# Last head group of a decoder's second attention: additions on VectorE, two calls of sums, low parts sooner on GpSimd

**Trace summary.** The page is one execution under the profiler, slowest core; times in us unless marked ns, Lnnn a source line. Parts: engine busy times, 40 slices in busy tenths (PEclk is TensorE's granted clock), DMA queues, the critical chain, the costliest instruction groups (busy, mean ns, idle before and its releaser), DMA issues.

```text
span 242.8 us, 3602 instructions; the slowest of 8 cores (240.7 to 242.8 us)
## 1 busy us (share of the span) xinstructions
PE 233.0 (96%) x1194; PEld 146.3 (60%) x1194; DVE 184.1 (76%) x261; ACT 144.2 (59%) x267; POOL 143.7 (59%) x155
## 2 busy tenths in 40 slices
PE   7999999999999989999999999999999999999990
PEld 7778878745444435447788887553543454468850
DVE  2569999978589899976761478957589898667864
ACT  4645642276598787852962351686677677616632
POOL 2079995059198951868990164059489806818263
PEclk9999999999999999999999999999999999999998
DMA  6998799572982050589068299773000000000004
GB/s 147 319 314 278 166 207 205 120 167 46 241 241 45 0 175 3 173 205 305 14 141 183 65 207 214 167 158 41 3 4 1 1 5 0 0 0 5 0 0 173
DMA packets 12196, 28.76 MB, mean 118 GB/s; under 512 B 4370, under 2 KB 4626, under 8 KB 11282
## 3 DMA queue, kind: packets, MB, share of 16 engines
q1 hardware_dynamic: 12178, 28.54, 45.7%
HBM read 14.70 MB, written 1.05 MB: 65 GB/s over the span
## 4 chain that ended last, share of the span: by engine, by line
PE 74%; DMA 8%; DVE 7%; ACT 4%; issue 3%; SPq 2%; POOL 1%; POOLq 0%; DVEq 0%
PE g L1447 14%; PE x L1335 11%; PE o_acc L1361 11%; PE g L1315 9%; PE g L1278 9%; PE x L1413 7%; PE s_acc L1377 5%; DMA q_stack<-neg_rows 4%; DMA acc<-rotary 4%; PE x L1568 1%; PE x L1553 1%; DVE o_lo L1020 1%; SPq L372 1%; DVE o_acc L933 1%; DVE s_acc L933 1%
## 5 line engine op out<-in xcount | busy, mean ns | idle before, releaser
L958 DVE TENSOR_REDUCE neg_max<-x 128x2 f32<-128x1024 f32 x64 | 75.5, 1214 | 16.6 <-PE x L1335 16.5
L749 ACT ACTIVATE prob<-g 128x512 f32<-128x512 f32 x112 | 60.8, 595 | 23.2 <-PE g L1447 22.5
L1447 PE MATMUL g<-q_stack,k_stack 98*128 98x512 f32 x128 | 46.9, 438 | 1.9 <-DMA q_stack<-neg_rows 1.8
L1447 PEld LDWEIGHTS g<-q_stack,k_stack 98*128 98x128 f32 x128 | 21.6, 187 | 36.9 <-ACT prob L749 23.3
L1335 PE MATMUL x<-k_stack,q_stack 96*128 96x512 f32 x128 | 38.5, 402 | 0.0
L527 POOL TENSOR_TENSOR acc<-prob 128x512 f32<-128x512 f32 x16 | 21.0, 1338 | 24.6 <-PE s_acc L1377 12.4
L527 POOL TENSOR_TENSOR acc<-res,prob 128x512 f32<-128x512 f32 x16 | 21.4, 1363 | 23.6 <-PE s_acc L1377 13.1
L1361 PE MATMUL o_acc<-prob,values 128*32 128x512 f32 x224 | 29.8, 604 | 0.0
L1335 PEld LDWEIGHTS x<-k_stack,q_stack 96*128 96x128 f32 x128 | 23.3, 189 | 6.7 <-DVE neg_max L958 1.6
L1278 PE MATMUL g<-x_hi,w_hi 128*128 128x512 f32 x48 | 19.4, 404 | 0.0
L1278 PE MATMUL g<-x_lo,w_hi 128*128 128x512 f32 x48 | 18.8, 392 | 0.0
(11 more groups left out here) (183 smaller groups left out, 444.0 us busy)
## 6 DMA issues: line engine op xcount, KB each, us to landing
k_stack<-prob SPq DMA_DIRECT2D x42, 128.0 KB, 2.4
q_stack<-o_hi SPq DMA_DIRECT2D x16, 128.0 KB, 2.7
q_stack<-acc SPq DMA_DIRECT2D x14, 128.0 KB, 2.3
prob<-xT SPq DMA_DIRECT2D x4, 256.0 KB, 5.5
prob<-a_wq SPq DMA_DIRECT2D x4, 256.0 KB, 8.3
acc<-rotary SPq DMA_DIRECT2D x2, 512.0 KB, 9.0
res<-rotary SPq DMA_DIRECT2D x2, 512.0 KB, 11.1
raw<-a_wv SPq DMA_DIRECT2D x1, 1024.0 KB, 11.6
```

The lines of the kernel that those rows point to most:

```text
L749: act.activation(p_tile(layer, n)[:, c], G[i % NG][:, :], ACT.Exp, scale=SCALE).then_inc(g_evac, 1)
L958: dve.reduce_max(neg_max[:, a % 2, col:col + 2], X[n % NX][:, :].rearrange("p (t k) -> p t k", t=2), AX.X, negate=True).then_inc(x_done, 1)
L1447: pe.matmul(g_bank(("score", layer, n, c))[:, :], k_stack[0:98, slot, P * kt:P * kt + P], q_stack[0:98, slot, :], start=True, stop=True).t ...
```

**Old kernel.**

| what | us |
|---|---|
| time, median of 3 runs (lowest to highest) | 245.07 (244.71 to 247.23) |
| the profiled execution's own time | 244.57 |
| its span on the slowest core | 242.8 |
| TensorE busy | 233.0 (96%) |
| VectorE busy | 184.1 (76%) |
| ScalarE busy | 144.2 (59%) |
| GpSimd busy | 143.7 (59%) |
| TensorE's share of the chain that ended last | 74% |

**Computes.**

```python
x = layernorm(x + self_attention(x))        # biases and rotary positions on q, k
x = layernorm(x + cross_attention(x, ctx))  # the second layer, where the change acts
x = layernorm(x + ffn(x))

# each attention: 16 heads of width 32, 512 queries, 512 keys
scores = einsum('bhqd,bhkd->bhqk', q, k) / sqrt(32)
attn   = softmax(scores, axis=-1)
out    = einsum('bhqk,bhkd->bhqd', attn, v) @ Wo
```

**Change tried.** In the second layer's last group, GpSimd no longer makes the first additions (steps 12 and 13); VectorE makes them in step 14, and right behind them adds step 14's exponentials to `acc` as well. So TensorE makes two calls of sums in the last step, over `acc` and over the last exponentials, where it made three. The exponentials of step 15 wait for VectorE's first additions instead of GpSimd's.

GpSimd takes the low parts of residual tiles 0, 1, 2 behind group 0 (tiles 0 and 1 were behind group 1), and tile 3 behind group 1 (tiles 2 and 3 were behind group 3). The two low parts of the feed-forward weights move from VectorE, step 14, to GpSimd behind group 1.

```diff
             def attention(layer, between):
-                for g in range(NGRP):
+                for g in range(NGRP - layer):
...
             def between_cross(g):
-                if g in (1, NGRP - 1):
-                    for t in (g - 1, g):
-                        pool.wait_ge(res_hi, t + 1)
-                        pool.tensor_tensor(x_lo[:, t], res[:, t], x_hi[:, t], ALU.subtract).then_inc(res_lo, 1)
+                for t in ((0, 1, 2), (3,), ())[g]:
+                    pool.wait_ge(res_hi, t + 1)
+                    pool.tensor_tensor(x_lo[:, t], res[:, t], x_hi[:, t], ALU.subtract).then_inc(res_lo, 1)
+                if g == 1:
+                    pool.wait_ge(f_hi, 2)
+                    pool.tensor_tensor(w_hi[2][:, 1], win_raw, w_hi[2][:, 0], ALU.subtract).then_inc(f_lo, 1)
+                    pool.tensor_tensor(wout_lo, wout_raw, wout_hi, ALU.subtract).then_inc(f_lo, 1)
...
-                            if kt3 < 2:
+                            if g3 == NGRP - 1:
+                                act.wait_ge(last_first, c + 1)
+                            elif kt3 < 2:
                                 act.wait_ge(acc_added, acc_count(q3, 1, c))
...
+            def add_last_first(c):
+                n = STEPS - KT
+                dve.wait_ge(s_full, 2 * NGRP - 1)
+                dve.wait_ge(g_evac, GI["score", CROSS, n + 1, c] + 1)
+                dve.tensor_tensor(acc[:, c], p_tile(CROSS, n)[:, c], p_tile(CROSS, n + 1)[:, c],
+                                  ALU.add).then_inc(last_first, 1)
+
+            def add_last_third(c):
+                n = STEPS - 2
+                dve.wait_ge(last_first, c + 1)
+                dve.wait_ge(g_evac, GI["score", CROSS, n, c] + 1)
+                dve.tensor_tensor(acc[:, c], acc[:, c], p_tile(CROSS, n)[:, c], ALU.add).then_inc(last_third, 1)
...
+                    if layer == CROSS and n == STEPS - 2:
+                        for c in range(NC):
+                            add_last_first(c)
+                        for c in range(NC):
+                            add_last_third(c)
                     between(n)
...
             def between_cross(n):
-                if n == 14:
-                    dve.wait_ge(f_hi, 2)
-                    dve.tensor_tensor(w_hi[2][:, 1], win_raw, w_hi[2][:, 0], ALU.subtract).then_inc(f_lo, 1)
-                    dve.tensor_tensor(wout_lo, wout_raw, wout_hi, ALU.subtract).then_inc(f_lo, 1)
...
-                    pe.wait_ge(acc_added, acc_count(q, 1, NC - 1))
+                    if layer == CROSS:
+                        pe.wait_ge(last_third, NC)
+                    else:
+                        pe.wait_ge(acc_added, acc_count(q, 1, NC - 1))
                     return sums(acc, start, stop)
...
                         pe.wait_ge(s_read, NGRP * layer + NGRP - 1)
-                        sums(p_tile(layer, n - 1), True, False)
-                        sum_rest(layer, NGRP - 1, start=False, stop=False)
+                        if layer == SELF:
+                            sums(p_tile(layer, n - 1), True, False)
+                        sum_rest(layer, NGRP - 1, start=layer == CROSS, stop=False)
                         pe.wait_ge(g_evac, GI["score", layer, n, NC - 1] + 1)
                         sums(p_tile(layer, n), False, True).then_inc(s_full, 1)
                         weighted(layer, n)
```

More of the change, by code:

```diff
@@ L239, in decoder @@
         p_used, acc_added, acc_finished = sem("p_used"), sem("acc_added"), sem("acc_finished")
-        acc_full = sem("acc_full")
+        acc_full, last_first, last_third = sem("acc_full"), sem("last_first"), sem("last_third")
         o_full, o_copied, s_full, s_read = sem("o_full"), sem("o_copied"), sem("s_full"), sem("s_read")
```

**Predicted.** The prediction took TensorE, in lockstep with ScalarE's exponentials, to bound the second layer. It summed +0.8 us for the late scaling and -0.65 us for the last step to about +0.15 us: 245.2 us, range 244.1 to 246.4 us.

**After the run.** Change in run time: +1.1%.

The changed kernel takes 248.06 us (median of 10 runs) against 245.91 us for the kernel before (10 runs beside them); the ratio is 1.011, with a 95% interval of 1.008 to 1.014. It is slower, and outside the predicted 244.1 to 246.4 us. The ratio leaves out the one execution of each ten in which a die ran at a clearly lower clock (271.03 us before, 261.99 us after).

A forecast was written before the change was run, and what follows sets the result against it.

The forecast's parts named there:

- The last step: Second layer's end: two calls of sums instead of three, the second starting near 211.2 instead of 211.89, 0.65 us gained.
- The late scaling: GpSimd's first-group scaling ends about 184.5 instead of 183.51, delaying ScalarE's copy and TensorE's next scores: 0.7 to 0.9 us lost.
- The row behind group 1: Two feed-forward low parts on GpSimd delay the third group's first additions some 1.5 us; exponentials come late enough, no loss.
- The rival it named: Third group's late additions hold exponentials and, contending with VectorE, delay the last maxima: another 1.5 us, 246.7 us; no separate chance.

**Why the prediction was wrong.**

**The main cause.** The change puts three GpSimd instructions in an unbroken row behind its last addition of the second head group, and on five of eight cores this row kept one VectorE addition, of two SBUF tiles into one, from running until the row was over: 4.79 to 4.95 us instead of 0.99. TensorE's sums waited 1.8 to 1.9 us for it. With one wait that keeps GpSimd's row back until that addition is done, and nothing else changed, the kernel took 244.98 us and the ratio to the kernel before fell from 1.011 to 1.0001 (0.997 to 1.0031).

**How far off.** The prediction added about 0.15 us. The medians differ by 2.15 us, 248.06 against 245.91 us. Another 0.8 us of its miss is the starting point: it counted from 245.07 us, the median of three executions of the kernel before, and the ten beside the changed kernel gave 245.91 us.

**The last step: right.** The prediction took 0.65 us off, two calls of sums instead of three with the second one held up by the last exponentials. Measured were 0.7 us on every core (10.86 to 10.89 instead of 11.56 to 11.59 us from the third group's sums to the last product). With only this part of the change the kernel took 245.43 us, ratio 0.9979 (0.9933 to 1.0026), so in the whole time the gain isn't shown.

**The late scaling: the mechanism was there, its size was not.** The step that said that three early low parts take 1.72 us each and make ScalarE's copy, and TensorE behind it, 0.7 to 0.9 us late was mis-sized. They took 3.76 to 3.78 us together, 1.25 us each, because VectorE beside them did only maxima of PSUM, and these and GpSimd's work did not lengthen each other; 1.72 us had been read in a stretch where VectorE was adding and subtracting SBUF tiles. With the added wait, which leaves the three early low parts where the change put them, the copy did wait 0.24 to 0.55 us for the scaling on six of eight cores (before, 0.21 to 0.23 us for TensorE), but the distance between the sums of the first and second group grew by 0.13 us at most. So this term of the sum, 0.7 to 0.9 us lost, was in truth about 0.1 us.

**The row behind group 1: missed, and this is the step that failed.** The prediction let the feed-forward low parts delay GpSimd's next additions by about 1.5 us and found that harmless. It put what the row does to VectorE's own addition, and to the sums that wait for it, at nothing and gave no reason. It named contention with VectorE only in a rival, for the last maxima. What the runs showed in its place is a loss of 2.8 us on each hit core, 2.1 us up to the second group's sums and 0.7 us up to the third's, and 2.5 us more where the clock fell. The rival it named, 246.7 us by late additions of the third group that hold exponentials, is not what happened either: in the changed kernel's trace no exponentials between 186 and 206 us wait for GpSimd on any core. With two instructions more in the row they did on one core, for 0.58 and 1.08 us.

**Why only some cores.** Wherever another GpSimd instruction followed at once (56 cores in seven traces), VectorE's addition was served when it began 0.83 to 0.86 us after the start of GpSimd's addition (1.28 us long), and shut out when it began at 0.50 to 0.80 us. In the kernel before, GpSimd was early, waited 0.88 to 0.89 us for VectorE's inverse and so started in step with it: all eight cores stood at 0.84 to 0.85 us. The three early low parts ate that slack: in the changed kernel GpSimd waited 0.15 to 0.25 us on the three served cores and not at all on the five hit ones, and the cores drifted to 0.60 to 0.85 us. With those three moved behind the third group, and a row of three still in place behind the second, all eight cores were served again (the kernel took 246.92 us, ratio 1.0042 with an interval of 0.9999 to 1.0085, as the moved row delayed VectorE in the last group). So it took both parts: the slack gone, and the longer row. The moment was not moved by itself in any run, and nothing tells why the border lies where it does. With a row of one instruction the shut-out addition lasted 2.44 to 2.60 us and the kernel took 245.54 us; with a row of five, 7.33 to 7.48 us and 252.06 us.

**The clock made it larger.** On two of the five hit cores, after TensorE's pause, the granted clock was 0.50 (the 1.2 GHz level) from 190 to 194 us, and the next distance between sums was 17.1 us instead of 14.6. On the other three, with the same pause, it stayed at 1.00. As the slowest core is measured, one such core can set the time, but the clock isn't the whole loss: in two executions no core's mean clock was under 0.99, and they took 246.5 us, the least of all, and 248.09 us. With the row of five, where TensorE's pause was 4.34 to 4.36 us, the clock fell on all seven hit cores. Why the shorter pause lowered it on some cores and not on others was not tried.

The Trainium skill, "SBUF — State Buffer", section "Who interferes with whom", says that VectorE and GpSimd share one pair of ports as an exclusive lock, that a VectorE instruction with two SBUF inputs contends with a GpSimd instruction that reads SBUF, and that a `tensor_reduce` never contends on this chip. The same page's section "Summary: rules for kernel authors" says that the second of two such instructions blocks fully until the first finishes. The traces agree on who contends and that it blocks: the two-input addition stood still, while a reduction of maxima took its usual 1.21 us beside GpSimd's work. By that rule the addition would have waited for the one GpSimd instruction then running, as on core 0 (0.99 us). On five cores it waited for that one and three more, and there the measurement decides.

**What to carry to other kernels.**

When GpSimd gets several SBUF-to-SBUF instructions in a row, look for every two-input VectorE instruction that can start within it, and reckon with the whole rest of the row as its possible length, not with one turn. If TensorE waits for that instruction, put one semaphore wait between, so that GpSimd begins its row only when VectorE's instruction is done. And treat a wait that seems idle as part of the schedule: the 0.88 us that GpSimd waited for VectorE kept the two in step, and work put in its place took that away. Last, read a gain of a few tenths of a us from distances between fixed points of the changed stretch: with the added wait the stretch from the first group's sums to the last product was 0.6 to 0.9 us shorter on every core than before, and the time of the slowest core did not show it.

**What the runs showed of the hardware that was not expected.**

- A VectorE `tensor_tensor` of 128x512 can be held for several GpSimd instructions on end: 2.44 to 2.60, 4.78 to 5.02 and 7.33 to 7.48 us with one, three and five of them behind the one running. Each GpSimd instruction in such a row takes 1.23 to 1.26 us from start to start, as it does beside maxima; where the engines take turns it is about 1.7 us.
- Which of the two happens went with the starting moment, in the same code on the eight cores of one chip: the latest start that was shut out came 0.80 us after that of GpSimd's instruction, the earliest that was served 0.83 us after it.
- Tiny VectorE instructions are held too: `b_inner` with 8 elements a partition took 1.25 us beside GpSimd's row instead of 0.22, and `floor` with 4 took 1.20 instead of 0.17. But they were served between two GpSimd instructions of the row.
- A pause of TensorE of 1.8 to 1.9 us was followed by a granted clock of 0.50 on two of five cores, worth 2.5 us on each. With the low parts moved and nothing else changed, the same pause was followed by a lower clock on three of seven cores, and a pause of 4.34 to 4.36 us on seven of seven.
